# Where the reciprocal square roots of two layer norms are computed in a fused Mamba and mixture-of-experts block

## The edit

Both reciprocal square roots become exp(-0.5 * ln(v + eps)) on ScalarE, and the shift (-mean * rstd) becomes one operation of VectorE. They get places of their own in the tables: `V2` and `V` on ScalarE, `SH2` and `SH` on VectorE; `R2` and `R` leave GpSimd. At the start ScalarE loads the table of exp and ln first and does the root of chunk 0 before the silu of the conditioning; the root of chunk 1 follows later in the start. In the tail the routing work that stood behind `LN2` now stands behind `SH2`.

```diff
@@ evict (ScalarE)
-            6: [[(('SU', 0), 1)], [], [(('HALO', 0), 2), (('RS', 0), 1)], []],
+            6: [[(('SU', 0), 1)], [(('V2', 0), -1)], [(('HALO', 0), 2), (('RS', 0), 1)], []],
...
-            10: [[(('GL', 0), -1), (('L0', 0), 1), (('RB', 1), -1)], [], [(('B', 0), -1)], [(('B', 1), -1)]],
+            10: [[(('GL', 0), -1), (('L0', 0), 1), (('RB', 1), -1)], [], [(('B', 0), -1), (('V', 0), 2)], [(('B', 1), -1)]],
@@ vector (VectorE)
-            6: [[(('LN2', 0), -1)], [], [], []],
+            6: [[(('LN2', 0), -1)], [], [(('SH2', 0), -1)], []],
...
-            10: [[], [(('SUM', 1), 0), (('LN', 0), 2)], [], []],
+            10: [[], [(('SUM', 1), 0), (('LN', 0), 2)], [], [(('SH', 0), 2)]],
@@ gps (GpSimd)
-            4: [(('R2', 0), -1)],
+            4: [],
...
-            8: [(('IN', 13), 0), (('R', 0), 2), (('G0', 0), -1)],
+            8: [(('IN', 13), 0), (('G0', 0), -1)],
@@ ScalarE
+            def deviation(f):
+                act.wait_ge(stats_ready, f + 1)
+                if known(f) and f == 0:
+                    act.wait_ge(zeroed, 4)
+                else:
+                    act.wait_ge(xn_ready, f)
+                nc.scalar.activation(rstd[:], mv[:, :, 1], ACT.Ln, bias=t["eps"][:, 0:1]).then_inc(rstd_step, 1)
+                act.wait_ge(rstd_step, f + 1)
+                nc.scalar.activation(rstd[:], rstd[:], ACT.Exp, scale=-0.5).then_inc(rstd_ready, 1)
+            def deviation2(f):
+                act.wait_ge(stats2_ready, f + 1)
+                nc.scalar.activation(rstd2[:], mv2[:, :, 1], ACT.Ln, bias=t["eps"][:, 0:1]).then_inc(rstd2_step, 1)
+                act.wait_ge(rstd2_step, f + 1)
+                nc.scalar.activation(rstd2[:], rstd2[:], ACT.Exp, scale=-0.5).then_inc(rstd2_ready, 1)
...
+            exp_table()
             act.wait_ge(a_loaded, 16)
             nc.scalar.activation(t["a"][:], t["a"][:], ACT.Exp).then_inc(a_exp, 1)
+            deviation(0)
             act.wait_ge(c_loaded, 16)
             nc.scalar.activation(cs, cT, ACT.Silu).then_inc(c_silu, 1)
@@ VectorE
+            def offset(f):
+                dve.wait_ge(rstd_ready, f + 1)
+                nc.vector.scalar_tensor_tensor(out=shift[:], in0=mv[:, :, 0], scalar=-1.0, in1=rstd[:], op0=ALU.mult, op1=ALU.mult).then_inc(shift_ready, 1)
@@ GpSimd (rsqrt2 likewise)
-            def rsqrt(f):
-                hold(pool, stats_ready, f + 1, held)
-                nc.gpsimd.tensor_scalar(mv[:, :, 1], mv[:, :, 1], EPS, None, ALU.add).then_inc(rstd_step, 1)
-                nc.gpsimd.tensor_scalar(mv[:, :, 0], mv[:, :, 0], -1.0, None, ALU.mult).then_inc(rstd_step, 1)
-                hold(pool, rstd_step, 3 * f + 2, held)
-                nc.gpsimd.tensor_tensor(rstd[:], mv[:, :, 1], t["mhalf"][:, 0:TT], ALU.pow).then_inc(rstd_step, 1)
-                hold(pool, rstd_step, 3 * f + 3, held)
-                nc.gpsimd.tensor_tensor(shift[:], mv[:, :, 0], rstd[:], ALU.mult).then_inc(shift_ready, 1)
```

More of the change, by code:

```diff
@@ L161, in fused_program @@
         scaled, ga_stored, gb_stored = sem("scaled"), sem("ga_stored"), sem("gb_stored")
-        x_loaded, second_loaded, stats_ready, rstd_step, shift_ready, xn_ready = sem("x_loaded"), sem("second_loaded"), sem("stats_ready"), sem("rstd_step"), sem("shift_ready"), sem("xn_ready")
+        x_loaded, second_loaded, stats_ready, rstd_step, rstd_ready, shift_ready, xn_ready = sem("x_loaded"), sem("second_loaded"), sem("stats_ready"), sem("rstd_step"), sem("rstd_ready"), sem("shift_ready"), sem("xn_ready")
         ln_step, hT_ready = sem("ln_step"), sem("hT_ready")
@@ L175, in fused_program @@
         xres_loaded, x1_ready = sem("xres_loaded"), sem("x1_ready")
-        ln2_step, stats2_ready, rstd2_step, shift2_ready, n2_ready = sem("ln2_step"), sem("stats2_ready"), sem("rstd2_step"), sem("shift2_ready"), sem("n2_ready")
+        ln2_step, stats2_ready, rstd2_step, rstd2_ready, shift2_ready, n2_ready = sem("ln2_step"), sem("stats2_ready"), sem("rstd2_step"), sem("rstd2_ready"), sem("shift2_ready"), sem("n2_ready")
         turned2, h2T_ready, back_made, back_kept, rows_stored = sem("turned2"), sem("h2T_ready"), sem("back_made"), sem("back_kept"), sem("rows_stored")
@@ L253, in fused_program @@
             15: []}
-        transfers = [('W2', 0), ('ACC2', 0), ('U', 5), ('D', 4), ('XR', 0), ('D', 6), ('U', 7), ('D', 5), ('D', 8), ('U', 10), ('WO', 0), ('D', 7),
-                     ('U', 13), ('D', 10), ('D', 9), ('BC', 0), ('X', 0), ('D', 11), ('ROWS', 0), ('D', 12), ('D', 13), ('D', 15), ('D', 14), ('LOG', 0),
-                     ('U', 15), ('D1', 0), ('U1', 2), ('D1', 2), ('D1', 1), ('D1', 3)]
+        transfers = [('W2', 0), ('ACC2', 0), ('U', 5), ('D', 4), ('XR', 0), ('D', 6), ('U', 7), ('D', 5), ('D', 8), ('U', 10), ('WO', 0), ('D', 7), ('U', 13), ('D', 10), ('D', 9),
+                     ('BC', 0), ('X', 0), ('D', 11), ('ROWS', 0), ('D', 12), ('D', 13), ('D', 15), ('D', 14), ('LOG', 0), ('U', 15), ('D1', 0), ('U1', 2), ('D1', 2), ('D1', 1), ('D1', 3)]
         FIRST_TRANSFERS = [("D", 0), ("D", 1), ("D", 2), ("U", 2), ("D", 3)]
@@ L795, in lump @@
                     logs(f, int(kind[1]))
+                elif kind == "V":
+                    deviation(f)
+                elif kind == "V2":
+                    deviation2(f)
                 elif kind == "N":
@@ L880, in _ @@
                     exp_table()
+                    deviation(1)
                     act.wait_ge(selectors, 1 + NF)
@@ L929, in layernorm2, with offset2 @@
                 last.then_inc(stats2_ready, 1)
+            def offset(f):
+                dve.wait_ge(rstd_ready, f + 1)
+                nc.vector.scalar_tensor_tensor(out=shift[:], in0=mv[:, :, 0], scalar=-1.0, in1=rstd[:], op0=ALU.mult, op1=ALU.mult).then_inc(shift_ready, 1)
+            def offset2(f):
+                dve.wait_ge(rstd2_ready, f + 1)
+                nc.vector.scalar_tensor_tensor(out=shift2[:], in0=mv2[:, :, 0], scalar=-1.0, in1=rstd2[:], op0=ALU.mult, op1=ALU.mult).then_inc(shift2_ready, 1)
             def add_delta(f, j):
@@ L1030, in do @@
                     layernorm2(f)
+                elif kind == "SH":
+                    offset(f)
+                elif kind == "SH2":
+                    offset2(f)
             def body(c, m):
@@ L1042, in _ @@
             layernorm(0)
+            offset(0)
             dve.wait_ge(selectors, 1 + NF)
@@ L1068, in _ @@
             nc.vector.tensor_scalar(t["cb2"][:], cols2_ps[:, KD:2 * KD, :], 1.0, None, ALU.add).then_inc(cols_kept, 1)
+            offset(1)
             for h in range(2):
@@ L1188, in _ @@
             ROUTED = {("Y", 1): [(choose, FIRST)], ("SUM", 3): [(pick, FIRST)], ("OP", 0): [(allot, FIRST)],
-                      ("LN2", 0): [(hand_out, FIRST), (settle, FIRST), (weigh, FIRST), (spread_slots, 0), (soften, LAST), (spread_slots, 1),
+                      ("SH2", 0): [(hand_out, FIRST), (settle, FIRST), (weigh, FIRST), (spread_slots, 0), (soften, LAST), (spread_slots, 1),
                                    (choose, LAST), (pick, LAST), (weigh, LAST), (allot, LAST), (hand_out, LAST), (settle, LAST)],
@@ L1232, in weigh_u @@
                 nc.gpsimd.tensor_tensor(us[:, half, 2 * h:2 * h + 2], delta[:, 2 * h:2 * h + 2], us[:, half, 2 * h:2 * h + 2], ALU.mult).then_inc(du_ready, 1)
[L1234 to L1241, removed]
             def gate_own(f):
@@ L1276, in do @@
                     states_in(f, j, (m + off) % 2)
[L1277 to L1280, removed]
                 elif kind == "G0":
@@ L1289, in body @@
                         do(item, c, m)
-            nc.gpsimd.memset(t["mhalf"][:], -0.5).then_inc(zeroed, 1)
+            nc.gpsimd.memset(t["eps"][:], EPS).then_inc(zeroed, 1)
             nc.gpsimd.memset(t["ident"][:], 0.0).then_inc(zeroed, 1)
@@ L1307, in scale @@
                 nc.gpsimd.dma_start(rows_out.rearrange("b p k d -> p b k d"), out).then_inc(stored, 16)
-            rsqrt(0)
-            rsqrt(1)
             pool.wait_ge(gates_loaded, 32)
@@ L1566, in build @@
                 "spread": spread, "gather": spread[:, 0, :], "state": sb("state", [P, NSET * NG]), "xpad": sb("xpad", [P, KI, T + KCONV - 1]),
-                "mhalf": sb("mhalf", [P, TT]),
+                "eps": sb("eps", [P, 1]),
                 "a": sb("a", [P, NSET * NG]), "cb": sb("cb", [P, KI]),
```

## The program it belongs to

```python
h = _layernorm(x) * (1 + ca) + sa            # x: (4, 2048, 256) f32
x = x + ga * mamba(h)                        # in_proj, conv, selective scan (512 channels x 16 states), gate, out_proj
h = _layernorm(x) * (1 + cb) + sb
x = x + gb * moe(h)                          # one shared expert, top 1 of 7 routed experts

def _layernorm(x, axis=-1, eps=1e-05):
    m = jnp.mean(x, axis=axis, keepdims=True)
    v = jnp.var(x, axis=axis, keepdims=True)
    return (x - m) / jnp.sqrt(v + eps)
```

## Where the time went without the edit

| | before |
|---|---|
| median of 3 runs | 2469.89 us (2469.07 to 2472.47) |
| profiled execution, its span | 2472.81 us, 2471.1 us |
| busy over the span | TensorE 88%, VectorE 79%, ScalarE 54%, GpSimd 80% |
| busy in 1000 to 1500 us | TensorE 453.6, VectorE 470.5, ScalarE 321.6, GpSimd 456.0 us |
| GpSimd, power in the second normalisation (L1239) | x16, 1044 ns each |
| GpSimd, its two additions and products (L1236, L1237, L1241) | x16 each, 267, 272 and 203 ns |
| VectorE, 128x4 reciprocal (L997) | x32, 159 ns each |
| VectorE, one scan (L967) | x768, 1263 ns each; x256, 1201 ns each |

### One profiled run, no edit

How to read it: one execution, slowest core, us unless ns; L and a number is a source line. 1 busy time by engine, 2 the same in 40 slices (tenths; PEclk the granted TensorE clock), 3 DMA queues, 4 the chain that set the end, 5 groups by cost and what they waited for, 6 DMA issues and landing times. The chain is left out here.

```text
span 2471.1 us, 31167 instructions
## 1 busy us (share of the span) xinstructions
PE 2179.9 (88%) x7668; PEld 1057.8 (43%) x7669; DVE 1946.6 (79%) x2106; ACT 1344.0 (54%) x2377; POOL 1981.0 (80%) x858
## 2 busy tenths in 40 slices
PE   8759999989989898989898989998975679999998
PEld 3214343434434343434343444343432455565665
DVE  2799898999999999989999999999999852222222
ACT  3666666666675757576666666666655212222221
POOL 1999898899989898989898989889889554555553
PEclk9868888898989898989898989989887889999999
DMA  5444242424242423333324324342322512222221
GB/s 156 134 112 98 66 99 77 100 67 112 80 100 66 104 71 98 81 98 83 98 70 99 91 74 120 86 101 68 92 71 60 192 51 82 86 85 85 87 85 47
DMA packets 148362, 224.37 MB, mean 91 GB/s; under 512 B 47187, under 2 KB 84577, under 8 KB 144098
## 3 DMA queue, kind: packets, MB, share of 16 engines
q1 hardware_dynamic: 134818, 182.40, 28.2%
q0 software_dynamic: 13376, 40.12, 5.3%
HBM read 99.46 MB, written 31.45 MB: 53 GB/s over the span
## 5 line engine op out<-in xcount | busy, mean ns | idle before, releaser
L1265 POOL TENSOR_TENSOR ring<-ring,reps 128x2048 f32<-128x2048 f32 x256 | 1154.5, 4529 | 41.4 <-ACT state L863 41.3
L967 DVE TENSOR_TENSOR_SCAN ring<-dA,state,ring 128x512 f32<-128x512 f32 x768 | 930.9, 1263 | 20.5 <-ACT dA L843 16.3
L843 ACT ACTIVATE dA<-d_rep,a 128x512 f32<-128x512 f32 x1024 | 689.7, 686 | 426.9 <-DVE ring L967 423.2
L1258 POOL TENSOR_TENSOR ring<-u_rep,reps 128x2048 f32<-128x2048 f32 x96 | 436.3, 4545 | 90.2 <-PE bank L585 90.2
L954 DVE TENSOR_TENSOR ring<-u_ps,reps 128x2048 f32<-128x2048 f32 x160 | 360.7, 2271 | 11.1 <-PE u_ps L575 5.7
L556 PE MATMUL bank<-n,w1s 128*128 128x512 f32 x512 | 268.3, 661 | 63.5 <-DVE delta L935 39.2
L585 PE MATMUL bank<-ring,spread 128*32 128x512 f32 x2048 | 285.2, 707 | 31.3 <-POOL ring L1265 26.8
L967 DVE TENSOR_TENSOR_SCAN ring<-dA,ring 128x512 f32<-128x512 f32 x256 | 294.1, 1201 | 20.7 <-ACT dA L843 19.5
L1539 DVE TENSOR_TENSOR hid<-z,sg 128x512 f32<-128x512 f32 x70 | 48.4, 692 | 293.8 <-ACT sg L1516 293.8
L1454 PE MATMUL z<-ring,hT 128*128 x560 | 260.7, 608 | 3.3 <-issue 1.9
L514 PE MATMUL bank<-xin,w_in 128*128 128x512 f32 x512 | 246.3, 621 | 9.1 <-ACT xin L696 9.1
(11 more groups left out here) (232 smaller groups left out, 2538.4 us busy)
## 6 DMA issues: line engine op xcount, KB each, us to landing
d_rep<-delta SPq DMA_DIRECT2D x1024, 64.0 KB, 2.0
reps<-bc_rows SPq DMA_DIRECT2D x128, 256.0 KB, 6.1
u_rep<-us SPq DMA_DIRECT2D x384, 64.0 KB, 2.0
xres<-in_x SPq DMA_DIRECT2D x16, 512.0 KB, 3.6
token_rows<-xpad SPq DMA_DIRECT2D x32, 256.0 KB, 2.3
token_rows<-xres SPq DMA_DIRECT2D x16, 512.0 KB, 2.9
xin<-in_x SPq DMA_DIRECT2D x15, 512.0 KB, 9.5
ring<-in_w SPq DMA_DIRECT2D x7, 1024.0 KB, 14.4
```

The lines of the kernel that those rows point to most:

```text
L843: nc.scalar.activation(dA[:, u % ABANK, :], d_rep[:, q, :], ACT.Exp, scale=t["a"][:, u:u + 1]).then_inc(da_ready, 1)
L967: nc.vector.tensor_tensor_scan(hs[:, s % RING, g, :], dA[:, u % ABANK, :], hs[:, s % RING, g, :], state[:, u:u + 1] if m else 0.0, ALU.mul ...
L1258: nc.gpsimd.tensor_tensor(hs[:, s % RING], u_rep[:, i % UBUF, :].unsqueeze(1).to_broadcast([P, NG, T]), b_rep[:, par, :].rearrange("p (g t ...
L1265: nc.gpsimd.tensor_tensor(hs[:, s % RING, :, :], hs[:, s % RING, :, :], c_rep[:, par, :].rearrange("p (g t) -> p g t", g=NG), ALU.mult).th ...
```

## Expected

The prediction took VectorE to set the pace in the chunk loop (busy 470.5 of 500 us). It added 0.5 us in each of 16 chunks, 8 us, less some 1.5 us in the tail: 2476 us, 8 times in 10 between 2461 and 2486.

## Timing with the edit

Run time went up by 5.0%.

The changed kernel takes 2593.7 us (2592.55 to 2595.35) where the kernel before takes 2469.48 us in the same comparison (2467.69 to 2472.47): ratio 1.0502, 95% interval 1.0484 to 1.052, slower by about 124 us. The profiled execution has a span of 2592.8 us, 121.7 us more than before.

A forecast was written before the change was run, and what follows sets the result against it.

The forecast's parts named there:

- the price of the new shift on VectorE: In the loop over chunks, VectorE pays about 0.1 us for each normalisation's 128x4 product.
- GpSimd's freed time would not reach VectorE: In the chunk loop, about 1.8 us taken off GpSimd twice a chunk only lengthens GpSimd's own waits.
- hold back one exponential for its new roots: At one normalisation per chunk, ScalarE's exponential ends near 967.3 instead of 966.27, so VectorE waits some 0.3 us.
- The 1.5 us that a shorter chain in the tail was to give back: In the tail, the shorter normalisation chain stands on the path and saves some 1.5 us.
- The prediction's way to a faster kernel: If TensorE's second sum follows GpSimd in most chunks, up to 2 us a chunk goes: 2446 us; chance of faster 0.22.

## Review

### Why the prediction was wrong

The prediction was 2476 us, 6 us more than before, in a range of 2461 to 2486 us; the kernel took 2593.7 us.

The step that failed is the price of the new shift on VectorE. It said that "VectorE pays about 0.1 us for each product", from a reciprocal of the same 128x4 size at 0.16 us. The products took 3.1 and 3.6 us in the mean, 107.5 us for 32, and that is the main cause: the span grew by 121.7 us. The reciprocal reads one tensor from SBUF, the product reads two, the mean and the root. In the trace all 26 long products end within 0.03 us of where a 4.5 us multiply of GpSimd ends (993.69 and 993.66 us, for one), and in the tail, with GpSimd idle, the product takes 0.16 us. So VectorE stood still until the multiply was over. Three runs show that this is the cause. With the same product written as four columns that read one tensor and take the root as a per-partition scalar, all else unchanged, no column took over 0.214 us and the kernel took 2499.5 us, 94 us less. With GpSimd's multiplies halved to 2.36 us the products' median halved from 4.1 to 2.0 us and the kernel took 2546.5 us. With an unused product of the same form put into the kernel before, inside GpSimd's multiplies, 32 of them took 56.0 us and the kernel 52 us more.

The Trainium skill has this on its page "SBUF — State Buffer", section "Who interferes with whom": a VectorE instruction with two SBUF inputs contends with a GpSimd instruction that reads SBUF, because its second input comes through an interface that the two share, and whichever starts second is blocked. The trace agrees beside the multiplies, with 4.1 us there and 0.16 us with GpSimd idle. The same section says that an instruction with at most one SBUF input, outside certain fast modes, doesn't contend, and the columns at 0.2 us agree. What doesn't agree is a product beside another kind of GpSimd instruction: with an unused product put into the kernel before, at the two places of the change (2481.7 us in one execution), two of its 30 instances lay wholly inside a 1.04 us power of GpSimd, which reads two 128x4 tensors from SBUF, and took 0.136 us each. There the measurement decides: what is shown here is a wait for the 128x2048 and 128x1024 multiplies, not for every GpSimd instruction.

Why 4.1 of 4.5 us and not half on average: the two engines run in step. In 24 of the 26 long products GpSimd's multiply begins 0.34 to 0.46 us ahead of the product; in one chunk of the changed kernel the multiplies begin at 989.16 and 1025.59 and the products at 989.51 and 1026.04. At the second place one event had released both engines, TensorE's sum, at 1020.91 (VectorE) and 1020.96 (GpSimd). With the unused product at the same two places of the kernel before, GpSimd's four small operations stood there. In one chunk the multiply began 0.02 us behind the product of one place, and over both places the products' median was 0.136 us. That taking the four operations off is what moves the multiply ahead of the product is read from these timelines, and no run tried it by itself.

The prediction's step that GpSimd's freed time would not reach VectorE held. In the changed kernel GpSimd's idle time before its multiplies rose from 41.4 to 234.5 us, part of it because VectorE itself ran later. With the roots on ScalarE and the shift left on GpSimd, it rose to 76.4 us while VectorE's wait for the sums stayed at 57.5 us against 58.9.

The prediction also said that ScalarE must hold back one exponential for its new roots, and that VectorE waits about 0.3 us a chunk for it, 5 us in all. That is nearly what is seen. The two scans of VectorE that follow the first normalisation's statistics take 2.63 us in the mean over 14 chunks, in the changed kernel as with the roots on ScalarE and the shift left on GpSimd, where the kernel before has 2.39 us: 0.24 us a chunk, 3.3 us in all, in gaps mostly too short for the lists of waits (VectorE's listed waits for the exponentials were 35.3 us with the roots alone and 35.8 before). The kernel with the roots alone on ScalarE took 8 us more than the kernel before (ratio 1.003, 1.002 to 1.004); what makes up the rest of the 8 us was not settled.

The 1.5 us that a shorter chain in the tail was to give back can't be told apart in these times. The prediction's way to a faster kernel, 2446 us if TensorE's sums followed GpSimd, didn't come: in one chunk of the changed kernel VectorE still waits 2.39 us for the second sum, 2.48 us before.

Of the 121.7 us in the spans, VectorE was busy for 109.5 us more, the products being 107.5, and idle for the other 12.2 us. In this idle time its wait for TensorE's state inputs went up from 5.7 to 31.1 us, and the wait for the sums down from 58.9 to 44.9. TensorE's mean granted clock fell at the same time, from 0.905 to 0.881; why is open, and no run held it fixed. It is not the main cause: with the unused product inside GpSimd's multiplies, in the kernel before, the clock was 0.909 and the kernel still took 52 us more.

### What to carry to other kernels

Before putting an operation on VectorE beside a busy GpSimd, count the tensors that it reads from SBUF, not its elements: with two, its price was what was left of GpSimd's running multiply, here mostly up to 4.2 us for four columns; two such instructions stood through further multiplies (7.98 and 9.04 us). In the kernel before, all of VectorE's frequent two-tensor operations in the loop take one from PSUM; a per-partition scalar does as well for tiny ones (0.2 us a column), and leaving the product on GpSimd was cheaper still (2478.9 against 2499.5 us). A duration that jumps between two values for one shape in the trace is a sign to lay the two engines' timelines side by side and compare the ends.

### What was not expected of the hardware

- An instruction's size says little here: 128x4 took 0.136 to 4.19 us in one form, in the same kernel.
- The wait shows as busy time of VectorE, not as idle time with a releaser, so no list of waits names it: the two groups of products have 107.5 us of busy time and list 0.6 us of idle time each.
- The turn does not always come at the end of the running instruction. With the halved multiplies, one product took 9.04 us. VectorE's timeline, then GpSimd's:

```profile
229.65 9.04 DVE L959 SCALAR_TENSOR_TENSOR shift<-mv,rstd 128x4 f32<-128x4 f32 x1
```

```profile
224.77 9.31 POOL L1286 TENSOR_TENSOR ring<-ring,reps 128x1024 f32<-128x1024 f32 x4
234.04 4.63 POOL L1277 TENSOR_TENSOR ring<-u_rep,reps 128x1024 f32<-128x1024 f32 x2
```

It ends at 238.69 with the last of six multiplies in a row (238.67), having started in the third. With the extra product inside GpSimd's rows of multiplies the longest took 7.98 us: it started 1.0 us into one multiply and ended with the next. All other products that waited, in the changed kernel and in these two runs, ended with the multiply in which they started; why these two didn't is open.
- A multiply that had only just begun did not hold the product. In three chunks of the changed kernel the multiply's row begins 0.02 to 0.03 us ahead of the product, and the product took 0.14 us. VectorE's timeline, then GpSimd's, for one of them:

```profile
611.84 0.14 DVE L959 SCALAR_TENSOR_TENSOR shift<-mv,rstd 128x4 f32<-128x4 f32 x1
```

```profile
611.82 4.56 POOL L1283 TENSOR_TENSOR ring<-ring,reps 128x2048 f32<-128x2048 f32 x1 [2.01 <-ACT state L882]
```

  With the extra product in the kernel before, at the change's own places, the multiply was 0.07 us ahead once, and that product took 4.45 us.
- A short GpSimd operation that reads SBUF did not hold the product at all. In that same run, VectorE's timeline and then GpSimd's power:

```profile
226.82 0.14 DVE L1033 SCALAR_TENSOR_TENSOR extra<-a,mhalf 128x4 f32<-128x4 f32 x1
```

```profile
226.48 1.04 POOL L1243 TENSOR_TENSOR rstd<-mv,mhalf 128x4 f32<-128x4 f32 x1 [0.18 <-POOL mv L1241]
```
